# Expert stage of a vision layer on Trainium2: four buffers, whole rows, and an fp32 down product

## What was changed

Only the expert stage changes. Raw weights and rows get four buffers in place of two, and the hardware loop covers four experts. Rows are loaded whole (321 columns), two neighbouring slots to a partition in one run of 2568 bytes; the two loads that fetched the weight column and the index column by single elements are gone, and VectorE reads both from the loaded rows. The down product takes the fp32 intermediate result and the fp32 weights as they are: eight fp32 matmuls in place of 24 fp16 ones, and no splitting of either. The gate and up products, the buffers of split parts (two), the scatter-add and its order stay. Loads of rows wait for `y_sb` (rows are read up to the result), those of the down weights for `y_ps`.

```diff
-    KIND = EHID
-
-    w1 = sb("e_w1", [FIRST, 2, 2, KIND])
-    w2 = sb("e_w2", [REST, 2, 2, KIND])
-    wd = sb("e_wd", [ECHUNK, 2, ECHUNKS, DIM])
+    KIND, DEEP = EHID, 4
+
+    w1 = sb("e_w1", [FIRST, DEEP, 2, KIND])
+    w2 = sb("e_w2", [REST, DEEP, 2, KIND])
+    wd = sb("e_wd", [ECHUNK, DEEP, ECHUNKS, DIM])
+    xb = sb("e_xb", [HALF, DEEP, 2, XCOLS])
...
-    wdh = sb("e_wdh", [ECHUNK, 2, ECHUNKS, DIM], fp16)
-    wdl = sb("e_wdl", [ECHUNK, 2, ECHUNKS, DIM], fp16)
-    xb = sb("e_xb", [HALF, 2, 2, DIM])
-    wt = sb("e_wt", [HALF, 2, 2])
-    tok = sb("e_tok", [HALF, 2, 2])
...
-    inter = sb("e_inter", [ECHUNK, 2, 2, CAP])
-    ih = sb("e_ih", [ECHUNK, 2, ECHUNKS, CAP], fp16)
-    il = sb("e_il", [ECHUNK, 2, ECHUNKS, CAP], fp16)
+    inter = sb("e_inter", [ECHUNK, 2, ECHUNKS, CAP])
...
     def steps(engine, step):
-        step(0, 0, 0, first=True)
-        for e in range(1, 4):
-            step(e, e // 2, e % 2)
-        with engine.Fori(2, EXPERTS // 2 - 1) as k:
-            for par in range(2):
-                step(2 * k + par, k, par)
-        step(EXPERTS - 2, EXPERTS // 2 - 1, 0)
-        step(EXPERTS - 1, EXPERTS // 2 - 1, 1, last=True)
+        for e in range(2 * DEEP):
+            step(e, e // DEEP, e % DEEP)
+        with engine.Fori(2, EXPERTS // DEEP - 1) as k:
+            for b in range(DEEP):
+                step(DEEP * k + b, k, b)
+        for e in range(EXPERTS - DEEP, EXPERTS):
+            step(e, e // DEEP, e % DEEP)
+
+    def at(e, value):
+        return isinstance(e, int) and e == value
+
+    def beyond(e):
+        return isinstance(e, int) and e >= EXPERTS
+
+    def ahead(q, b, n):
+
+        return q + (b + n) // DEEP, (b + n) % DEEP
...
-            rows = xdisp.rearrange("(e t p) c -> e p t c", t=2, p=HALF)
+            rows = xdisp.rearrange("(e p t) c -> e p t c", t=2, p=HALF)
...
+            def load_rows(e, b):
+                sp.dma_start(xb[:, b], rows[bass.ds(e, 1)].rearrange("e p t c -> (e p) t c")).then_inc(x_in[b], 16)
...
-            def load_columns(e, p):
-
-                src = xdisp[bass.ds(e * CAP, CAP), :].rearrange("(t p) c -> p t c", p=HALF)
-                sp.dma_start(wt[:, p], src[:, :, bass.ds(DIM + e, 1)].rearrange("p t o -> p (t o)"),
-                             allow_slow_non_contiguous=True).then_inc(r_in[p], 16)
...
+            for e in range(DEEP - 1):
                 load_rows(e, e)
                 load_up(e, e)
                 load_down(e, e)
-            load_columns(0, 0)
-
-            def step(e, half, par, first=False, last=False):
-                loads = not (isinstance(e, int) and e >= EXPERTS - 2)
-                if loads:
-                    sp.wait_ge(xt_ps, e + 1)
-                    load_rows(e + 2, par)
+            load_up(DEEP - 1, DEEP - 1)
+
+            def step(e, q, b):
+                near = (b + DEEP - 1) % DEEP
+                if not beyond(e + DEEP - 1):
+                    need(sp, y_sb, e)
+                    load_rows(e + DEEP - 1, near)
+                if not beyond(e + DEEP):
                     sp.wait_ge(low_w[1], e + 1)
-                    load_up(e + 2, par)
-                if not last:
-                    need(sp, y_sb, e)
-                    load_columns(e + 1, 1 - par)
-                if loads:
-                    sp.wait_ge(low_d, e + 1)
-                    load_down(e + 2, par)
+                    load_up(e + DEEP, b)
+                if not beyond(e + DEEP - 1):
+                    need(sp, y_ps, e)
+                    load_down(e + DEEP - 1, near)
...
-            def down(e, p):
-                pe.wait_ge(low_d, e + 1)
+            def down(e, q, b):
+                pe.wait_ge(d_in[b], 16 * (q + 1))
                 need(pe, y_sb, e)
                 for tile in range(2):
                     s = slice(tile * HALF, (tile + 1) * HALF)
                     for j in range(ECHUNKS):
                         if tile == 0 and j % 2 == 0:
-                            pe.wait_ge(low_i[j // 2], e + 1)
-                        for part, (l, r) in enumerate(((ih, wdh), (ih, wdl), (il, wdh))):
-                            ins = mm(PS[0:HALF, BY, tile * DIM:(tile + 1) * DIM], l[:, p, j, s], r[:, p, j, :],
-                                     start=(j == 0 and part == 0), stop=(j == ECHUNKS - 1 and part == 2))
+                            pe.wait_ge(gate_sb, 2 * e + j // 2 + 1)
+                        ins = mm(PS[0:HALF, BY, tile * DIM:(tile + 1) * DIM], inter[:, b % 2, j, s], wd[:, b, j, :],
+                                 start=(j == 0), stop=(j == ECHUNKS - 1))
...
-            def high_down(half, p):
-                act.wait_ge(d_in[p], 16 * (half + 1))
-                copy(wdh[:, p], wd[:, p], SPLIT).then_inc(high_d, 1)
...
-            def high_inter(e, p, m):
-                act.wait_ge(gate_sb, 2 * e + m + 1)
-                copy(ih[:, p, 2 * m:2 * m + 2], inter[:, m]).then_inc(high_i, 1)
...
-            def low_down(e, p):
-                dve.wait_ge(high_d, e + 1)
-                V.scalar_tensor_tensor(wdl[:, p], wd[:, p], SPLIT, wdh[:, p], ALU.mult, ALU.subtract).then_inc(low_d, 1)
...
+            def gate(e, p, m):
                 if m == 0:
-                    need(dve, low_i[0], e)
+                    need(dve, y_ps, e - 1)
                 dve.wait_ge(silu_sb, 2 * e + m + 1)
-                V.tensor_tensor(inter[:, m], act_g[:, m], PS[0:ECHUNK, BU + m, 0:2 * CAP].rearrange(
+                V.tensor_tensor(inter[:, p, 2 * m:2 * m + 2], act_g[:, m], PS[0:ECHUNK, BU + m, 0:2 * CAP].rearrange(
                     "p (j s) -> p j s", j=2), ALU.mult).then_inc(gate_sb, 1)
 
-            def low_inter(e, p):
-                dve.wait_ge(high_i, 2 * e + 2)
-                V.tensor_tensor(il[:, p, 2:4], inter[:, 1], ih[:, p, 2:4], ALU.subtract).then_inc(low_i[1], 1)
-
-            def result(e, half, p):
-
+            def result(e, q, b):
+                p = b % 2
+                dve.wait_ge(x_in[b], 16 * (q + 1))
                 dve.wait_ge(y_ps, e + 1)
-                dve.wait_ge(r_in[p], 32 * (half + 1))
                 need(dve, added, 32 * (e - 1))
-                V.scalar_tensor_tensor(sink[:, p], tok[:, p], 0.0, t["sinks"][:], ALU.is_equal, ALU.mult
+                token, weight = xb[:, b, :, XCOLS - 1], xb[:, b, :, bass.ds(DIM + e, 1)]
+                V.scalar_tensor_tensor(sink[:, p], token, 0.0, t["sinks"][:], ALU.is_equal, ALU.mult
                                        ).then_inc(sink_sb, 1)
                 V.scalar_tensor_tensor(yb[:, p], PS[0:HALF, BY, 0:2 * DIM].rearrange("p (t d) -> p t d", t=2),
-                                       1.0 / (SPLIT * SPLIT), wt[:, p].unsqueeze(2).broadcast_to([HALF, 2, DIM]),
-                                       ALU.mult, ALU.mult)
+                                       1.0 / SPLIT, weight.broadcast_to([HALF, 2, DIM]), ALU.mult, ALU.mult)
                 dve.wait_ge(sink_sb, e + 1)
-                V.scalar_tensor_tensor(tokn[:, p], tok[:, p], float(SINK), sink[:, p], ALU.add, ALU.add
-                                       ).then_inc(y_sb, 1)
+                V.scalar_tensor_tensor(tokn[:, p], token, float(SINK), sink[:, p], ALU.add, ALU.add).then_inc(y_sb, 1)
...
-            def low_inter(e, p):
-                pool.wait_ge(high_i, 2 * e + 1)
-                nc.gpsimd.tensor_tensor(il[:, p, 0:2], inter[:, 0], ih[:, p, 0:2], ALU.subtract).then_inc(low_i[0], 1)
```

More of the change, by code:

```diff
@@ L1232, in experts @@
     act_g = sb("e_act", [ECHUNK, 2, 2, CAP])
-    inter = sb("e_inter", [ECHUNK, 2, 2, CAP])
-    ih = sb("e_ih", [ECHUNK, 2, ECHUNKS, CAP], fp16)
-    il = sb("e_il", [ECHUNK, 2, ECHUNKS, CAP], fp16)
+    inter = sb("e_inter", [ECHUNK, 2, ECHUNKS, CAP])
     yb = sb("e_yb", [HALF, 2, 2, DIM])
[L1238 to L1241, removed]
+    w_in = [sem(f"w_in{b}") for b in range(DEEP)]
+    d_in = [sem(f"d_in{b}") for b in range(DEEP)]
+    x_in = [sem(f"x_in{b}") for b in range(DEEP)]
     high_w = [sem(f"high_w{m}") for m in range(2)]
     low_w = [sem(f"low_w{m}") for m in range(2)]
-    high_d, low_d = sem("high_d"), sem("low_d")
     xt_ps, high_x, low_x = sem("e_xt_ps"), sem("high_x"), sem("low_x")
@@ L1247, in experts @@
     silu_sb, gate_sb = sem("silu_sb"), sem("gate_sb")
-    high_i = sem("high_i")
-    low_i = [sem(f"low_i{m}") for m in range(2)]
     y_ps, y_sb = sem("y_ps"), sem("y_sb")
@@ L1276, in _, with load_up, load_down @@
         def _(sp):
-            rows = xdisp.rearrange("(e t p) c -> e p t c", t=2, p=HALF)
+            rows = xdisp.rearrange("(e p t) c -> e p t c", t=2, p=HALF)
             dn = Wd.rearrange("e (j p) d -> e p j d", p=ECHUNK)
[L1280 to L1284, removed]
+            def load_rows(e, b):
+                sp.dma_start(xb[:, b], rows[bass.ds(e, 1)].rearrange("e p t c -> (e p) t c")).then_inc(x_in[b], 16)
+            def load_up(e, b):
                 up = Wgu[bass.ds(e, 1)].rearrange("e p (k f) -> (e p) k f", k=2)
[L1286 to L1290, removed]
```

(122 more changed lines are left out.)

## What the kernel has to compute

```python
xb = x[token_buf].reshape(E, CAP, H)                  # E=128, CAP=192, H=192
gu = jnp.einsum('ech,ehf->ecf', xb, W_gate_up)        # 192 x 192 by 192 x 928
g, u = jnp.split(gu, 2, axis=-1)
inter = jax.nn.silu(g) * u                            # 192 x 464
yb = jnp.einsum('eci,eih->ech', inter, W_down)        # 192 x 464 by 464 x 192
yb = yb * w_buf.reshape(E, CAP, 1)
routed = jnp.zeros((T, H), x.dtype).at[token_buf].add(yb.reshape(E * CAP, H))
```

## The kernel as it stood

| | us |
|---|---|
| median of 3 runs | 4450.93 (4440.2 to 4451.61) |
| the profiled execution | 4429.95 |
| its span in the profile | 4428.3 |

### One profiled run, no edit

The page is one execution under the profiler, slowest core; times in us unless marked ns, Lnnn a source line. Parts: engine busy times, 40 slices in busy tenths (PEclk is TensorE's granted clock), DMA queues, the critical chain, the costliest instruction groups (busy, mean ns, idle before and its releaser), DMA issues. The chain is left out here.

```text
span 4428.3 us, 91637 instructions
## 1 busy us (share of the span) xinstructions
PE 3828.6 (86%) x30008; PEld 3455.0 (78%) x30008; DVE 3211.9 (73%) x8509; ACT 2147.5 (48%) x6309; POOL 1711.2 (39%) x1558
## 2 busy tenths in 40 slices
PE   3667499999999999999999999999857777777776
PEld 3667478888888888888888888888757777777776
DVE  3445467787777778778778777777757777777776
ACT  1333254454444444445445444444345556555554
POOL 1444513433333333333343333333334444444444
PEclk9888799999999999999999999999978889888888
DMA  8999201000000000000000000000066677666665
GB/s 113 183 189 208 78 14 36 21 15 12 12 13 11 12 11 10 11 11 10 10 10 10 9 9 10 8 9 7 8 131 149 150 151 153 148 144 145 146 148 116
DMA packets 297388, 292.33 MB, mean 66 GB/s; under 512 B 115657, under 2 KB 253917, under 8 KB 293636
## 3 DMA queue, kind: packets, MB, share of 16 engines
q1 hardware_dynamic: 224628, 250.50, 24.4%
q0 software_dynamic: 72704, 41.11, 6.3%
HBM read 209.05 MB, written 167.03 MB: 85 GB/s over the span
## 5 line engine op out<-in xcount | busy, mean ns | idle before, releaser
L692 POOL DMA_INDIRECT xdisp<-xrow,slot x768 | 798.5, 1040 | 1224.6 <-DVE slot L1102 881.9
L912 ACT ACTIVATE probT<-PS 99x396 f32<-99x396 f32 x640 | 320.1, 500 | 715.8 <-PE PS L770 715.8
L940 ACT ACTIVATE prob<-PS,nmax 99x197 f32<-99x197 f32 x1280 | 530.7, 423 | 221.8 <-DVE nmax L1129 220.0
L1516 POOL DMA_INDIRECT out_h<-e_yb,e_tokn x256 | 374.4, 1462 | 557.3 <-DMA out_h<-e_yb,e_tokn 440.6
L1129 DVE TENSOR_REDUCE nmax<-PS 99x2 f32<-99x394 f32 x640 | 358.4, 560 | 197.4 <-PE PS L760 188.5
L760 PE MATMUL PS<-kT,qT 128*99 128x198 f32 x2048 | 447.9, 341 | 0.9 <-ACT prob L940 0.9
L720 PE MATMUL PS<-probT,vn 99*32 99x198 f32 x2048 | 439.8, 337 | 3.7 <-ACT probT L912 3.7
L812 PE MATMUL PS<-k_wsd,inter 116*99 116x192 f32 x2048 | 381.3, 330 | 0.6 <-DVE inter L1022 0.6
L760 PEld LDWEIGHTS PS<-kT,qT 128*99 128x99 f32 x2048 | 313.1, 165 | 84.3 <-ACT prob L940 41.8
L770 PEld LDWEIGHTS PS<-k_ident,prob 99*99 99x99 f32 x2560 | 310.0, 166 | 83.5 <-DVE prob L1018 42.0
L1018 DVE TENSOR_TENSOR prob<-prob,invs 99x394 f32<-99x394 f32 x640 | 360.5, 563 | 6.9
(11 more groups left out here) (225 smaller groups left out, 11263.9 us busy)
## 6 DMA issues: line engine op xcount, KB each, us to landing
e_w<-in_L_ffn_W_gate_up SPq DMA_DIRECT2D x128, 464.0 KB, 5.3
e_wd<-in_L_ffn_W_down SPq DMA_DIRECT2D x128, 348.0 KB
ximg<-in_x SPq DMA_DIRECT2D x64, 588.0 KB
xdisp<-empty SPq DMA_DIRECT2D x8, 3852.0 KB, 61.2
e_w<-in_L_ffn_W_gate_up SPq DMA_DIRECT2D x128, 232.0 KB, 7.3
e_xb<-xdisp SPq DMA_DIRECT2D x128, 144.0 KB, 7.9
xdisp<-xrow,slot POOLq DMA_INDIRECT x768
hseq<-hbuf POOLq DMA_DIRECT2D x8, 1176.0 KB, 20.5
```

Of the source, the lines that this page charges most:

```text
L692: nc.gpsimd.indirect_dma_start(xdisp[:, :], bass.IndirectOffsetOnAxis(slot[0:rows, p, tile, k:k + 1], 0), xrow[0:rows, p, tile, :], None, ...
L912: return nc.scalar.activation(dst, src, ACT.Copy)
L940: ins = nc.scalar.activation(prob[:, n % 2, tile, 0:TOKENS], tiles(n % 2, ROWS, PADDED, TOKENS)[:, tile, :], ACT.Exp, bias=nmax[:, n % 2, ...
L1516: nc.gpsimd.indirect_dma_start(out[:, :], bass.IndirectOffsetOnAxis(tokn[:, p, tile:tile + 1], 0), yb[:, p, tile, :], None, bounds_check=N ...
```

## A guess before measuring

The prediction took the adding of results in DRAM to bound the expert stage. Landings shorter by 1.1 us times 128 give 141 us, loop and row waits perhaps another 10 us: 4300 us, between 4210 and 4410.

## Measured

The edit cost 1.3% of the run time.

The changed kernel is slower, by 1.3%: 4503.39 us (median of 4 runs, 4499.06 to 4511.47) against 4449.26 us (median of 4, 4440.2 to 4451.61), a ratio of 1.0133 with a 95% interval of 1.0117 to 1.0149. The profiled execution has a span of 4501.3 us, 73.0 us more than before. All of it lies in the expert stage: the first scatter-add starts at 3254.34 us (3255.2 before), and from one expert's pair to the next it then takes 9.73 us on average, against 9.15 before; 127 times the difference of 0.58 is 74 us.

A forecast was written before the change was run, and what follows sets the result against it.

The forecast's parts named there:

- What bounds the stage: Expert stage: adding results in DRAM is the bound, not TensorE; scatter-add landings are 44.5% of the chain of waits.
- Less work for the load queue: Expert stage loads: 384 of 1304 packets per expert, each carrying one number, go, against 99 KB more of row data.
- The rows' wait: Expert stage: rows arriving are 15.6% of the chain, not simply won, since a tight scatter chain already hides that wait.
- The 10 us: Expert stage: the fourfold loop and the vanished row waits may give another 10 us.
- Loads also come earlier and steadier: Expert stage: mean scatter landing falls from about 6.7 to 5.6 us, period to 8.2 us, saving 141 us over 128 experts.
- The other side: Expert stage: larger, earlier row loads crowd the scatter's packets; landing 7.5 us, period 10.1 us, about 4553 us; slower, chance 0.08.
- Eight fp32 products: Down product on TensorE: 0.186 us each, 1.5 us for eight in place of 24 fp16 ones; TensorE stays below the period.

## Looking back

### Why the prediction was wrong

It forecast 4300 us and a faster kernel, and the kernel took 4503.39 us, 1.3% more than before. Point by point:

- **What bounds the stage: right.** Each expert's pair of scatter-adds waits for the pair before it to land. That chain had 44.5% of the stage's waits in landings before and has 65.4% after, with an unchanged 2.6 us between a landing and the next expert's second scatter.
- **Less work for the load queue: right.** Dropping 384 packets of one number for each expert outweighed 97 KB more of rows: the queue's work fell from 4.8 to 4.4 us of all engines per expert.
- **The rows' wait is "not simply won": right.** It shrank from 185 us of the chain (15.6% of 1188) to 59 us (4.7% of 1261), and that bought nothing, since the scatter chain beneath it had become longer. The 10 us that the prediction hoped for from it were not seen.
- **"Loads also come earlier and steadier", so the landing falls from 6.7 to 5.6 us: wrong, and the step that failed.** The landing rose to 7.2 us (before it was 6.5 on average on the chain). The loads did become steady, but right beside the scatter. What decided here was not how much is loaded but when. The new kernel keeps the rows until the result is formed, so their load waits for `y_sb`, and that wait stands first in SyncE's order, ahead of the up and down weights. Once the rows are there in time, compute runs ahead of the scatter chain, and `y_sb` itself waits for a landing: VectorE idled 566.5 us, 116 times, for a landing before it wrote a result, and never before the change. One event then starts the next scatter and releases all 1285 KB of loads. They are issued from 0.05 to 1.8 us after the first scatter (before: spread over the period, a median of 2.1 us after it for the up weights and 6.9 for rows), and the landing takes 4.0 us more than the 3.2 us that it takes with no load in flight.
- **The main cause, shown.** With the up and down weights alone released 1.6 us later, by loading rows two experts ahead in place of three, so that SyncE's wait for the result no longer stands right before the weights, and with the same bytes, products and layout, the kernel took 4387.84 us: 1.1% less than the kernel before (interval 0.5 to 1.6%), where the change is 1.3% above it. The period fell from 9.73 to 8.64 us. With weights and rows released later still (medians of 3.7 to 5.6 us after the first scatter), the scatter took its bare 3.2 us in mid-stage with all loads made; there the rows came too late and the kernel took 4690.16 us.
- **The other side was forecast for another reason.** Its landing of 7.5 us was close to the measured 7.2, but it blamed larger row loads and a deeper prefetch. With narrow rows, element loads and the old layout back, and all loads still issued at the scatter's start, the ratio was 1.0213, not below 1. It had 0.08 of the chances, which was too few: the diff shows the new wait at the head of SyncE's step, and the rows showed that the landing swings by 3 us with what runs beside it. That swing follows the loads, as the trace of before shows: the landing that began at 3915.67 took 8.68 us with down weights issued at 3912.39, rows at 3913.21 and up weights at 3915.45, the one at 3907.53 took 5.55 us with only up weights near it.
- **TensorE: off in size, right in effect.** Eight fp32 products were put at 1.5 us, from 381.3 us over 2048 instructions. The trace counts two instructions for one such product: 16 per expert, 3.6 us on average over the stage (464.9 us over 128) and 2.8 us where the full clock was granted. It cost next to nothing, since TensorE waits for the scatter: the line holds 1.1% of the chain. With the weight loads left out TensorE was the bound, at 6.2 us per expert and full clock, far below 9.7. The fp32 down product was a gain: with the fp16 one back in the changed kernel the time was 4558.86 us.

How the loads lengthen the landing is only partly seen. In the trace after, over 16 pairs between 3600 and 3990 us, the loads' packets start to move about 1 us after the first scatter's issue and the scatter's own only after 3 us and more; with the weight loads left out those came after about 2 us. So the loads are in front, though they are issued behind. And the last part of the landing isn't a crowd. The pair that landed at 3926.98 had 28 of its 224 packets left at 3924.5, and from there on the engines were only 28% busy, 23.3% with the load queue's packets, of 768 bytes, the size of one row of the down weights. On average, too, some 28 scatter packets come later than 7 us after the first issue, beside such packets at about a quarter of all engines' time. With the weights released 1.6 us later only about 3 come that late, and the landing became shorter by this end. Whether the down weights' load holds these last packets up wasn't tested: no run moves or reshapes it alone.

The Trainium skill ("DMA: Bandwidth & Descriptors", section "Issuing engines are not separate DMA queues") says that DMAs of SyncE and GpSimd share the same 16 engines and interleave; the longer landing agrees with that. The same page of the Trainium skill (section "Queues, rings and completion order") says that an engine takes turns between its queues, a packet at a time. By turns of equal length the scatter, with 1.6 us of work (16.4% of 1261 us over 128), would be delayed by about as much again, an estimate; the measured 4.0 us is more than twice that, and which packets took turns on which engine no trace here shows.

### What to carry to other kernels

Before freeing an engine or a buffer, ask which event will then release the loads, and what else that event starts; a wait at the head of an in-order DMA queue passes its timing on to everything behind it. If a chain of small dependent DMAs is the bound, try to keep bulk loads out of its first microseconds, but not so late that they close a chain of their own: with the weights 1.6 us later the ratio to the kernel before fell here from 1.0133 to 0.9894, with weights and rows 3 us and more later it rose to 1.0576.

### What was not expected of the hardware

- A scatter-add of 192 rows landed in 3.2 us alone and in 7.2 us when 1285 KB of loads were issued beside it. The loads' packets moved first, about 1 us after the first scatter's issue against 3 us and more for its own, though they were issued after it; and its last 28 packets came while the engines were 28% busy.
- A fp32 product of 116 x 96 by 116 x 192 shows as two instructions, and 16 of them took 2.81 us at the full granted clock (from 3927.85 us) and 3.6 us on average, where the kernel before spent 24 fp16 products on the same result.
- TensorE's granted clock was lower in the runs in which it idled more: from 3500 to 3900 us it was busy for 305 of 400 us at 0.87 of the full clock after the change, for 326 at 0.94 with the period at 8.6 us, for all 400 at 1.00 (2.4 GHz) with the weight loads left out, and for 293 at 0.82 in the run with weights and rows latest.
